# Attention and FFN block on eight cores: softmax sums applied to the outputs, sums through DRAM, and a new order of inputs and instructions

## The edit

- The softmax probabilities stay unnormalised. VectorE takes one reciprocal of the four row sums of a pair; the reciprocals are written to DRAM and read back broadcast to all partitions, and VectorE multiplies the attention output of the pair by them as it leaves PSUM (ScalarE copied it before). The last pair is normalised before its transposes.
- The query sums of squares, which must move between partitions, went by four small VectorE instructions per unit of 128 queries. From the second group on they go through DRAM, and one instruction per group follows.
- The last step of the rounding of FFN weights goes from VectorE to GpSimd; its exponent table becomes bf16, read from the upper half words.
- Inputs are laid out by the host so that each partition reads one run; tables, mask and norm weights are one load.
- The own queries are cut out once, in fp32, and the first two query projections are plain fp32 matmuls. Half of the rope tables goes to VectorE.
- The order of many instructions changes: key heads come later, the FFN one iteration later.

The core of the diff:

```diff
+            def write_inverse(n):
+                if not 0 <= n < NP - 1:
+                    return
+                sp.wait_ge(inv_done, n + 1)
+                if n >= 2:
+                    sp.wait_ge(inv_in[n % 2], 16 * (n // 2))
+                sp.dma_start(scratch_inv[n % 2].rearrange("(i p) -> p i", p=P), inv_sum[:, n % 2],
+                             allow_slow_non_contiguous=True).then_inc(inv_out[n % 2], 16)
+            def read_inverse(n):
+                if not 0 <= n < NP - 1:
+                    return
+                sp.wait_ge(inv_out[n % 2], 16 * (n // 2 + 1))
+                if n >= 2:
+                    sp.wait_ge(oT_done, n - 1)
+                sp.dma_start(inv_all[:, n % 2], scratch_inv[n % 2:n % 2 + 1].broadcast_to([P, NB * P])).then_inc(inv_in[n % 2], 16)
...
+            for t in range(1, LAST):
+                write_inverse(t)
+                write_sums(t + 4)
+                if t % 2 == 1:
+                    read_sums((t + 3) // 2)
+                read_inverse(t)
...
# PE
-                pe.wait_ge(probs_ready[i], n + 1)
+                pe.wait_ge(exp_done[i] if n < NP - 1 else probs_ready[i], n + 1 if n < NP - 1 else 1)
...
+                    for k in range(CC):
+                        mm = pe.matmul(q_bank(u)[:], xq[:, k, c * P:(c + 1) * P], wq_raw[:, 0, k], start=(k == 0), stop=(k == CC - 1))
...
             def body(t):
                 scores(t + 1, 3)
+                q_transposes(t + 3)
+                transposes(t, 0)
                 transposes(t, 3)
+                scores(t + 1, 0)
                 scores(t + 1, 2)
-                scores(t + 1, 0)
+                scores(t + 1, 1)
                 transposes(t, 2)
-                transposes(t, 0)
-                q_transposes(t + 3)
                 weighted_values(t - 1)
-                scores(t + 1, 1)
                 transposes(t, 1)
# DVE
-            def q_mean_square(u):
+            def q_mean_square(q):
+                if not 1 <= q < NQ:
+                    return
+                dve.wait_ge(sums_in[q % 2], 32 * ((q - 1) // 2 + 1))
...
+                dve.tensor_scalar(q_meansq[:, q % 2].rearrange("p j i -> p i j"), q_spread[:, q % 2], RMS_EPS * D, None, ALU.add).then_inc(q_ms, 1)
...
+            def oT_scale(n):
...
+                dve.wait_ge(out_ready, n + 1)
...
+                    dve.wait_ge(inv_in[n % 2], 16 * (n // 2 + 1))
+                    inv = inv_all[:, n % 2].rearrange("p (i h r) -> p h i r", h=2, r=R0)
+                    dve.tensor_tensor(dst, src, inv, ALU.mult).then_inc(oT_done, 1)
...
+            x_copy(0)
+            x_copy(1)
             norm_weights()
-            x_copy(1)
...
             def body(t):
                 masked_min(t + 1, 3)
+                q_rotate(t + 4)
+                if t % 2 == 0:
+                    q_mean_square((t + 2) // 2)
                 pT_low(t, 3)
                 masked_min(t + 1, 2)
-                q_rotate(t + 4)
                 q_low(t + 3)
-                pT_low(t, 2)
-                inverse(t + 1, slice(2, 4))
+                if t - 1 in keys_at:
+                    k_scale(keys_at[t - 1])
+                oT_scale(t - 1)
                 masked_min(t + 1, 1)
                 masked_min(t + 1, 0)
+                pT_low(t, 2)
                 pT_low(t, 0)
+                pT_low(t, 1)
                 if t in wf_at:
                     wf_exponent(wf_at[t])
                     wf_magic(wf_at[t])
-                pT_low(t, 1)
-                if t - 1 in wf_at:
-                    wf_round(wf_at[t - 1])
-                q_mean_square(t + 4)
-                inverse(t + 1, slice(0, 2))
+                inverse(t + 1)
# POOL
-            def normalise(n, i):
-                if not 0 <= n < NP - 1:
-                    return
-                pool.wait_ge(inv_done, 2 * n + (1 if i >= 2 else 2))
-                p = probs[:, n % 2, tri(i)]
-                pool.tensor_scalar(p, p, inv_sum[:, n % 2, i:i + 1], 1.0, ALU.mult, ALU.mult).then_inc(probs_ready[i], 1)
+            def wf_round(i):
+                pool.wait_ge(wf_sum, i + 1)
+                pool.tensor_tensor(wf_target(i), wf_raw[:, i % WFR], wf_pow[:, i % 2], ALU.subtract).then_inc(wf_done, 1)
```

More of the change, by code:

```diff
@@ L23, with build @@
 GELU_C2 = GELU_C1 * 0.044715
[L26 to L37, removed]
+def build(nc, x, own, first, wq, wk, wv, wo, wf, consts, out):
+    R, C = out.shape
+    NB = x.shape[1] // C
+    S, D = NB * P, P
     CC = C // P
[L39 to L42, removed]
+    H, KV = 4 * wq.shape[0], 4
+    R0, RT = R // NB, R // P
+    F = 1024
     FC = F // P
@@ L53, in build @@
     NWF = (2 * CC * F + FC * C) // 512
+    NTAB = NB + RT
+    NCONST = P + NTAB * D + 2 * D
     NG = FC // 2
-    assert D == P and C == 256 and NB == 4 and KV == 4 and R0 == 64 and RT == 2 and CC == 2 and F == 1024 and NP == 16
-    LATE, LAST = 12, NP + 1
+    assert wf.shape[0] == NWF and C == 256 and NB == 4 and KV == 4 and R0 == 64 and RT == 2 and CC == 2 and F == 1024 and NP == 16
+    LATE, LAST = 13, NP + 1
     wf_at = {i + 1: i for i in range(NWF)}
-    middle = {1: ("T", 1), 3: ("T", 2), 7: ("T", 3), 9: ("U", 0), 10: ("U", 1), 11: ("G", 2), 14: ("U", 3), 15: ("D", 0), 16: ("D", 1)}
-    end = {9: ("G", 0), 10: ("G", 1), 11: ("U", 2), 13: ("G", 3)}
-    keys_at = {1: 2, 5: 3}
+    middle = {2: ("T", 1), 5: ("T", 2), 9: ("T", 3), 10: ("U", 0), 11: ("U", 1), 12: ("G", 2), 14: ("U", 3), 15: ("D", 0), 16: ("D", 1)}
+    end = {10: ("G", 0), 11: ("G", 1), 12: ("U", 2), 13: ("G", 3)}
+    keys_at = {1: 1, 4: 2, 8: 3}
     uses = [("Q", u) for u in range(4)]
@@ L282, in load_own, with write_sums @@
-            def load_own():
-                for a in range(2):
-                    sp.dma_start(y_sb[a * R0:(a + 1) * R0], own_rows[a, 0]).then_inc(own_in, 16)
+                sp.dma_start(wf_raw[:, i % WFR], wf[i]).then_inc(wf_in[i % WFR], 16)
+            def write_sums(u):
+                if not 2 <= u < NU:
+                    return
+                q, c = u // RT, u % RT
+                sp.wait_ge(q_sq, u + 1)
+                if q >= 3:
+                    sp.wait_ge(sums_in[q % 2], 32 * ((q - 1) // 2))
+                sp.dma_start(scratch_sums[q % 2, c], q_sumsq[:, u % 2]).then_inc(sums_out[c], 16)
@@ new lines, in read_sums @@
+            def read_sums(q):
+                if not 1 <= q < NQ:
+                    return
+                for c in range(RT):
+                    sp.wait_ge(sums_out[c], 16 * q)
+                if q >= 3:
+                    sp.wait_ge(q_ms, q)
+                rows = scratch_sums[q % 2].rearrange("c (a r) (h j) -> h r (c a) j", h=2, r=R0)
+                for h in range(2):
+                    sp.dma_start(q_spread[h * R0:(h + 1) * R0, q % 2], rows[h]).then_inc(sums_in[q % 2], 16)
+            def write_inverse(n):
[6 more added lines that the diff above has]
+                             allow_slow_non_contiguous=True).then_inc(inv_out[n % 2], 16)
@@ L288, in _ @@
-            sp.dma_start(idf[:], ident).then_inc(ident_in, 16)
-            sp.dma_start(wk_sb[:, :, 0:D], wk_rows[:, :, 0:D]).then_inc(wk_in[0], 16)
+                sp.dma_start(x_sb[:, 2 * j:2 * j + 2].rearrange("p j c -> p (j c)"), x[:, 2 * j * C:(2 * j + 2) * C]).then_inc(x_in[j], 16)
+            sp.dma_start(first_sb[:], first).then_inc(first_in, 16)
             load_wq(0)
-            load_tables(0, cos_k, sin_k, 0, NB)
-            for a, row in ((0, q_w), (1, k_w)):
-                sp.dma_start(norm_w[:, a], row.rearrange("(o d) -> o d", o=1).broadcast_to([P, D])).then_inc(norms_in, 16)
@@ L299, in _ @@
+            load_wo(0)
             for i in range(WFR):
                 load_wf(i)
-            load_wo(0)
-            load_wq(2)
-            load_own()
             load_wo(1)
             load_wq(3)
-            for t in range(-1, LAST):
-                if t % 2 == 0 and 3 <= t // 2 + 4 < NQ:
-                    load_wq(t // 2 + 4)
+            write_sums(2)
+            write_sums(3)
+            sp.dma_start(y_sb[:].rearrange("p c n -> p (c n)"), own).then_inc(own_in, 16)
+            write_inverse(0)
@@ L310, in _ @@
+            read_sums(1)
+            read_inverse(0)
+            load_wq(4)
+            write_sums(4)
+            for t in range(1, LAST):
[4 more added lines that the diff above has]
+                read_inverse(t)
+                if t % 2 == 1 and (t + 9) // 2 < NQ:
+                    load_wq((t + 9) // 2)
                 if WFR <= t < NWF:
@@ L365, in k_transposes @@
                 for i in range(NB):
-                    mm = pe.transpose(kT_bank(g)[:, i * P:(i + 1) * P], k_a[:, i], idf[:])
+                    mm = pe.transpose(kT_bank(g)[:, i * P:(i + 1) * P], k_a[:, i], idf)
                 mm.then_inc(kT_ready, 1)
@@ L409, in q_transposes @@
                 for h in range(4):
-                    mm = pe.transpose(bank_m[:, h * P:(h + 1) * P], rope_a[:, u % 2, h * D:(h + 1) * D], idf[:])
```

(115 more changed lines are left out.)

376 lines of the change are left out of this document (183 added, 193 removed).

## The computation

```python
xn = layernorm(x)                                # x: (4, 512, 256)
q = rope(rms_norm(xn @ Wq) * q_norm_w)           # 32 heads of 128
k = rope(rms_norm(xn @ Wk) * k_norm_w)           # 4 key heads of 128
v = xn @ Wv                                      # 4 value heads of 128
p = softmax(causal(q @ k.T / sqrt(128)))         # fp32
attn = (p @ v).reshape(...) @ Wo                 # 4096 -> 256
gate, up = e4m3(xn) @ e4m3(w_gating[0]), e4m3(xn) @ e4m3(w_gating[1])
ffn = e4m3(gelu(gate) * up) @ e4m3(w_linear)     # 256 -> 1024 -> 256
out = x + attn + ffn
```

## Baseline

| | us |
|---|---|
| time, median of 3 runs (range) | 208.16 (207.92 to 208.91) |
| span of the profiled execution | 207.4 |
| VectorE (DVE) busy, 487 instructions | 176.4 (85%) |
| TensorE (PE) busy, 1013 matmuls and transposes | 175.4 (85%) |
| GpSimd (POOL) busy, 148 instructions | 132.1 (64%) |
| ScalarE (ACT) busy, 499 instructions | 130.3 (63%) |
| share of the chain that ended last: DVE, PE, issue, DMA | 50%, 26%, 11%, 6% |

### Its profile

The page is one execution under the profiler, slowest core; times in us unless marked ns, Lnnn a source line. Parts: engine busy times, 40 slices in busy tenths (PEclk is TensorE's granted clock), DMA queues, the critical chain, the costliest instruction groups (busy, mean ns, idle before and its releaser), DMA issues.

```text
span 207.4 us, 3758 instructions; the slowest of 8 cores (202.6 to 207.4 us)
## 1 busy us (share of the span) xinstructions
PE 175.4 (85%) x1013; PEld 148.0 (71%) x1013; DVE 176.4 (85%) x487; ACT 130.3 (63%) x499; POOL 132.1 (64%) x148
## 2 busy tenths in 40 slices
PE   6435999984999979998988799988997779699993
PEld 2235888982887868887876688876987568569872
DVE  3407985779999999999999999998999998998562
ACT  2122866786787758686947396775878456457820
POOL 0146895557977988676979886786577844740300
PEclk9965899999699999999999999999999978969998
DMA  5669983300020033103410401130020001200001
GB/s 141 166 128 229 295 222 116 101 0 3 2 101 2 2 104 135 67 3 101 155 51 3 152 0 51 31 127 25 26 95 9 0 0 32 71 5 0 0 0 51
DMA packets 11731, 14.51 MB, mean 70 GB/s; under 512 B 704, under 2 KB 8384, under 8 KB 11712
## 3 DMA queue, kind: packets, MB, share of 16 engines
q1 hardware_dynamic: 11712, 14.29, 23.3%
HBM read 14.02 MB, written 0.26 MB: 69 GB/s over the span
## 4 chain that ended last, share of the span: by engine, by line
DVE 50%; PE 26%; issue 11%; DMA 6%; ACT 4%; SPq 2%; DVEq 1%; ACTq 0%
DVE probs L755 9%; DVE q_meansq L727 8%; PE bank_y L494 6%; DVE pT_lo L778 6%; DMA norm_w<-in_k_w 6%; DVE wg L795 5%; DVE rope_a L660 4%; DVE rope_b L663 3%; DVE wf_pow L785 3%; PE bank_t L457 2%; DVE q_lo L738 2%; PE bank_o L324 1%; PE bank_o L323 1%; PE bank_o L322 1%; PE bank_q L322 1%
## 5 line engine op out<-in xcount | busy, mean ns | idle before, releaser
L1038 ACT ACTIVATE probs<-probs,exp_bias 128x512 f32<-128x512 f32 (+2 forms) x64 | 36.0, 565 | 27.7 <-DVE exp_bias L755 27.5
L1251 POOL TENSOR_SCALAR probs<-probs,inv_sum 128x512 f32<-128x512 f32 (+3 forms) x60 | 36.3, 612 | 25.3 <-DVE inv_sum L764 25.3
L755 DVE CUSTOM_DVE_ANT_0 probs<-bank_s,maskf,q_scale 128x512 f32<-128x512 f32 (+2 forms) x64 | 33.6, 539 | 5.2 <-PE bank_s L324 4.7
L457 PE MATMUL bank_t<-idf,probs 128*128 128x128 f32 x160 | 27.9, 281 | 10.0 <-POOL probs L1251 8.6
L494 PE MATMUL bank_y<-wo_sb,oT 128*128 128x256 f32 x128 | 32.2, 397 | 1.0 <-ACT oT L1065 1.0
L778 DVE TENSOR_TENSOR pT_lo<-bank_t,pT_hi 128x384 fp32r<-128x384 f32 (+1 forms) x64 | 28.5, 448 | 3.3 <-ACT pT_hi L1052 3.3
L457 PEld LDWEIGHTS bank_t<-idf,probs 128*128 128x128 f32 x160 | 19.4, 143 | 16.4 <-POOL probs L1251 12.2
L494 PEld LDWEIGHTS bank_y<-wo_sb,oT 128*128 128x128 f32 x128 | 24.5, 198 | 5.3 <-issue 1.9
L1244 POOL TENSOR_TENSOR rope_a<-rope_a,rope_b 128x512 f32<-128x512 f32 x16 | 20.6, 1288 | 9.3 <-DVE rope_b L663 9.3
L1052 ACT ACTIVATE pT_hi<-bank_t 128x384 fp32r<-128x384 f32 (+1 forms) x64 | 25.1, 417 | 1.1 <-PE bank_t L457 1.1
L1199 POOL TENSOR_TENSOR wq_lo<-wq_raw,wq_hi 128x512 fp32r<-128x512 f32 x16 | 20.5, 1286 | 6.0 <-ACT wq_hi L959 6.0
(11 more groups left out here) (130 smaller groups left out, 439.0 us busy)
## 6 DMA issues: line engine op xcount, KB each, us to landing
wq_raw<-in_wq SPq DMA_DIRECT2D x8, 512.0 KB, 3.8
wo_sb<-in_wo SPq DMA_DIRECT2D x8, 512.0 KB, 3.5
wf_raw<-in_w_gating SPq DMA_DIRECT2D x8, 256.0 KB, 7.4
wf_raw<-in_w_linear SPq DMA_DIRECT2D x4, 256.0 KB, 2.8
x_sb<-in_x SPq DMA_DIRECT2D x2, 256.0 KB, 3.1
wv_sb<-in_wv SPq DMA_DIRECT2D x1, 512.0 KB, 12.5
wk_sb<-in_wk SPq DMA_DIRECT2D x1, 384.0 KB, 13.8
y_sb<-in_x SPq DMA_DIRECT2D x2, 128.0 KB, 8.8
```

The costliest lines, as they stand in the source:

```text
L457: mm = pe.transpose(bank_t[i % 2][:, to:to + P], probs[:, n % 2, first:first + P], idf[:])
L755: dve.tensor_tensor_reduce(probs[:, r, tri(i)], bank_s[i % 2][:, part_of_bank(i)], maskf[:, S - w:S], scale=q_scale[:, q % 3, i // 2, s:s ...
L1038: act.activation(p, p, ACT.Exp, bias=exp_bias[:, n % 2, i:i + 1], scale=-1.0, accum_out=row_sum[:, n % 2, i:i + 1]).then_inc(exp_done[i], 1)
L1251: pool.tensor_scalar(p, p, inv_sum[:, n % 2, i:i + 1], 1.0, ALU.mult, ALU.mult).then_inc(probs_ready[i], 1)
```

## On the chip

Run time went up by 89.2%.

The changed kernel takes 395.9 us (median of 4 runs, 393.3 to 400.4); the kernel before takes 208.5 us. The ratio is 1.892, 95% interval 1.878 to 1.907: nearly twice as slow, where 194 us were forecast. In some executions of either kernel the cores of one die show a lower granted clock than the others and take longer; the ratio leaves those out, so it differs a little from 395.9 / 208.5.

What follows compares the result with a forecast made beforehand. VectorE was taken to set the pace for longest, with TensorE taking over as the bound after the change. The terms summed as 208.2 - 8.5 (loop) - 5 (start) - 1 (fp32 projections), about 194 us, range 187 to 201.

Steps and rivals of the forecast that it cites:

- the worst case: In the loop, DRAM trips return late on one in-order queue; scaling waits 2 us beyond 1.5 us freed per iteration: 214 us.
- What VectorE saves: Rounding and most small query-sum instructions leave VectorE, output scaling and seven new instructions join: net about 22 us less.
- the rounding is gone: Rounding of the FFN weights leaves VectorE, taking 11.7 + 4.7 us off it.
- the output scaling: VectorE scales 16 attention outputs out of PSUM, priced like a 0.69 us addition: 11.0 us added.
- That the query sums go through DRAM: On VectorE, 56 of 64 small instructions (19.0 of 21.7 us) give way to seven new ones (2.4 us).
- TensorE takes over as the bound: In the loop, stages of 90 and 50 us would need 84 and 47 to 48 us, gaining 8 to 9 us.
- At the start: Before the loop, the input copy going first and loads with longer runs per partition landing sooner: 5 us for both.
- The 1 us for the plain fp32 projections: At the first query projections, running them in plain fp32 was to give about 1 us more.

## Review

### Why the prediction was wrong

The forecast was 194 us; the kernel took 395.9 us against 208.5 before, 1.892 times as long (1.878 to 1.907).

**The main cause is the write of the reciprocals of the row sums to DRAM.** For each of 15 pairs of heads 512 values go out as separate pieces of 4 bytes, each next to pieces that come from other partitions, and the sync engine waits for the confirmation before it reads them back and issues the loads behind them. On the seven cores whose trace has it, this write took 18.5 to 23.3 us to land (medians). The issues of two such writes are 22.1 us apart on average, and VectorE stood idle 133.2 us for the values. Written in another order, as 128 pieces of 16 bytes, and with the same computation, the kernel took 223.6 us, the write 7.0 us on its slowest core. With the trip of the reciprocals left out it took 214.0 us.

**It is how the pieces lie in DRAM, not how many or how small they are.** With the broadcast copy read from an input in both, 512 pieces of 4 bytes that lie 4 bytes apart gave 348.1 us, the write landing in 12.1 to 14.5 us (medians of the five cores whose trace has it); 64 bytes apart they gave 213.2 us and 2.2 to 5.6 us (eight cores). The remaining 48 us, from 348.1 to 395.9, come with reading back from the scratch just written; the landing of the write itself then is at 18.5 to 23.3 us. The Trainium skill, "DMA: Bandwidth & Descriptors", section "Specifications", says that transfers of less than 512 bytes make the DMA engine read, modify and write. This case agrees with it only in part: pieces of 4 bytes are far below that bound in both runs, and only those that are neighbours were slow. That transfer engines wait for each other over one small stretch of DRAM fits these numbers, but no run here looks inside: this reason is not shown.

**The step that failed** was to treat the trips through DRAM as transfers that fit into an iteration: the sum that gives 194 us has no term for them. Only the worst case had one, a wait of about 2 us beyond the 1.5 us that each of 15 iterations saves, some 3.5 us per scaling. The mechanism named there was the right one: an in-order queue, and VectorE waiting for the scaling's operand. Its size was off: VectorE waited 8.9 us per scaling, and the queue behind the write held the whole loop at 22 us per pair. The worst case does not add up either: 15 times 2 us on 208 us, with the gain at the start lost, is 238 us and not 214. Nothing in the profile before priced a small write to DRAM, and the one sign of its shape, `allow_slow_non_contiguous=True` in the diff, was not weighed, so the term was a guess inside a sum of measured ones. For the 16-byte pieces of the query sums leaving it out did no harm: with the reciprocals' trip gone, that write landed in 2.6 us in the median. The Trainium skill, again "DMA: Bandwidth & Descriptors", section "Anatomy of one DMA — SWDGE (gpsimd) path", puts the fixed part of a transfer of that path at about 2 us, most of it the receipt from the target memory. The 2.5 and 2.6 us of the two fast writes here, from the sync engine's queue, lie near that.

**What VectorE saves** was forecast as 22 us. The terms that the sum names came out: the rounding is gone (16.4 us), the query sums fell by 16 us, and the output scaling, priced at 0.69 us, took 0.692. In the changed kernel the whole is 22.7 us (153.7 us busy instead of 176.4), but that match is partly luck. With the reciprocals' trip left out, and the loop dense, the same 430 instructions took 161.4 us, a saving of 15.0. The sum left out what the change adds to VectorE, half of the rope tables (2.6 us) among it. In the stalled kernel that was hidden by a bf16 step of the weights' rounding, which took 371 ns each time there and 790 ns in the dense loop (4.5 and 9.5 us in all).

**That the query sums go through DRAM** was counted as a gain of 17 us on VectorE. With neither trip (ones in place of the reciprocals, and the small instructions back) the kernel took 227.3 us, with the query sums' trip alone 214.0 us, so it gives 13.3 us. With neither trip the kernel is still 19 us slower than before the change, and not by the clock alone: cores whose mean clock was 0.93 to 0.95 took 217.6 to 223.9 us (202 to 208 before). VectorE was busy 181.5 us there, against 176.4 before. What in the rest of the change costs this is open. The chain that ended last gave the write of the query sums 32% of the changed kernel, the same as that of the reciprocals. Yet with the reciprocals' trip alone the kernel still took 376.6 us: the confirmation of the query sums came late mainly because of the other write. A share of the chain tells what was waited for at the end, not what made it late.

**That TensorE takes over as the bound** came true at a lower clock than the forecast assumed. With the reciprocals' trip left out, TensorE was busy 88.2 of 90 us in the loop. But its granted clock was 0.81 there, on all eight cores of the profiled execution, neither full speed (1.00, 2.4 GHz) nor half of it (0.50, 1.2 GHz). Before the change, with 80.5 of 90 us busy, it was 0.98. So it issued 462 matmuls in those 90 us against 458 before, and nothing was gained. With TensorE held back at the start two cores kept clock 1.00 in one execution. They issued 489 and 487 matmuls in the 90 us, where the same cores issued 474 and 458 before the change. By these counts the work of 90 us would take 87.2 and 84.6 us (an estimate), where the forecast said 84. TensorE was busy only 82 of 90 us on them, VectorE 83, so at 1.00 neither alone sets the pace. In one execution of the kernel without the reciprocals' trip two cores with mean clocks 0.99 and 0.96 took 196.5 and 198.7 us, the other six, at 0.82 to 0.83, 209.2 to 212.3. The lower clock thus costs about 12 us; at the pace of those two cores a kernel whose reciprocals come for free would take about 200 us (an estimate), still some 6 us above the forecast, which no run places. The Trainium skill, "TensorE: Matmul & The Clock Gate", section "Part 1: The HAM clock gate", describes a peak-current limit that takes a whole die to 13/16 of the clock when its cores run matmuls densely; 13/16 is the 0.81 of this trace. In the execution with TensorE held back it was not the whole die: of cores 4 to 7 two stayed at 1.00 beside two at 0.81.

**What the clock hangs on** was tried once: in the kernel without the reciprocals' trip TensorE was held at the start, so that it sat idle early on as before the change. On six of eight cores of the profiled execution the clock fell to 0.81 again (on core 0 by 28 us, after dense work from 20 us on), and the kernel took 219.7 us. The early start is therefore not what keeps it low. In its profiled execution the kernel before works as densely between 20 and 50 us (28.0 of 30 us busy at 0.97) and keeps its clock, so how busy TensorE is does not explain it alone. It is not immune: in one other execution two of its cores had a mean clock of 0.80 and it took 213.0 us. What decides is open.

**At the start** 5 us were forecast from better loads and the copy that no longer stands behind them. The norm tables were there at 10.3 us instead of 16.5, and on the slowest core the first matmul of the scores started at 27.6 us instead of 32.5: 4.9 us, about as forecast. The four cores that had started by 29.1 us before gained only 0.2 to 2.1 us. The 1 us for the plain fp32 projections had no such ground. Before, the first two projections are 12 passes, 0.43 us apart at clock 0.50 and 0.23 us apart at 1.00, and took 4.1 us; now they are 8 passes 0.43 us apart at 1.00 and took 3.4 us. At clock 1.00 the 12 would take 2.8 us, so there was no gain to count.

### What to carry to other kernels

Before values go through DRAM scratch, look at how the write falls into pieces and where neighbouring pieces come from: let each partition write its values as one run and put the reordering into the view of the engine that reads the copy, and keep confirmed writes out of the path of a queue that the loop depends on. A row for a store of the same shape, taken from a run, belongs in the sum before such a trip is called hidden. When a change moves the bound to TensorE, work out its time at the lower granted clock too (0.81 here), and not only at the clock it had while it waited for others. And take a saving of busy time from a loop that is dense: a stalled one can flatter it, as 22.7 us against 15.0 did here.

### What the runs showed of the hardware

- A write of 512 pieces of 4 bytes from 128 partitions to DRAM landed in 2.5 us (median of 15, core 3; 2.2 to 5.6 us over the cores) with the pieces 64 bytes apart, and in 14.5 us (core 3; 12.1 to 14.5 us over five cores) with the pieces 4 bytes apart. As 128 neighbouring pieces of 16 bytes, read back as a broadcast, it took 7.0 us (3.9 to 7.8 over the cores); the query sums, written in pieces of that size, took 2.6 us when no such read stood near them. Which part of the 7.0 us is the reading back was not isolated.
- Reading a 2 KB stretch to all 128 partitions right after it was written cost about 48 us over 15 trips, against reading the same amount from an input, with the pieces of the write 4 bytes apart.
- The granted clock of TensorE has a level of 0.81 besides 1.00 and 0.50. It set in at 13 us in the kernel without the reciprocals' trip and held until 175 us, but for 3.4 us at 0.50. In the kernel before it does not hold for any stretch of the profiled execution; in one other execution two of its cores had a mean of 0.80.
- The small 64x2 instructions of VectorE took 339 ns in the kernel before and 447 ns among the instructions of the changed one with neither trip. A bf16 instruction of 128x512 took 371 ns in the stalled kernel and 790 ns in the dense one. The cause of neither was looked for.
